# Column loads issued by SyncE before the edge loop, and the second layer norm's statistics taken tile by tile with roots by Newton steps

## The chip, the cores and the metric

The kernel runs on one core of a Trainium2 chip. The metric is device microseconds for one execution, as the median of several runs. PE is TensorE, DVE is VectorE, ACT is ScalarE, POOL is GpSimd and SP is SyncE. All five run their own instruction streams and meet only at semaphores.

## The reference

Four blocks on 2,500 nodes of 256 features and 80,000 typed edges, sorted by target. Each block normalises the rows of x and adds its result to x.

```python
x = x + L0_gnn(_layernorm(x), src, dst, edge_type_8, ...)   # relational graph layer
x = x + L0_ffn(_layernorm(x)[None], ...)[0]                 # gated feed-forward, top 1249 nodes of 2500
x = x + L1_gnn(_layernorm(x), edge_index, ...)              # two GIN layers with batch norm
x = x + L1_ffn(_layernorm(x)[None], ...)[0]                 # shared and expert MLPs

def _layernorm(x, axis=-1, eps=1e-05):
    m = jnp.mean(x, axis=axis, keepdims=True)
    v = jnp.var(x, axis=axis, keepdims=True)
    return (x - m) / jnp.sqrt(v + eps)

def L0_ffn(x, attention_mask, wr, br, w1, b1, w2, b2):      # shortened
    weights = (jnp.einsum('bsd,do->bso', x, wr) + br)[..., 0]
    _, idx = jax.lax.top_k(weights, k)                      # k = s // 2, kk = k - 1
    h = jax.nn.gelu(jnp.einsum('bkd,dh->bkh', sel, w1) + b1)
    y = (jnp.einsum('bkh,hd->bkd', h, w2) + b2) * w_sel[..., None]
    return processed + x                                    # y put at the chosen rows
```

## The kernel before

The nodes lie in 20 tiles of 125 rows (`NT`, `TP`), or 5 groups of 4 tiles (`G`, `TG`). X stays in SBUF all the time as `X[125, 20, 256]`. The schedule is written by hand: each engine has one stream of instructions, and semaphores tie them.

**Edge phase (97 to 870 us of the span).** The edges are visited in columns of 128, in 100 groups of 25 target nodes, five groups (lanes) to a tile. For each visit POOL gathers 128 normalised rows from DRAM into one of 17 ring slots (L513), DVE builds two one-hot matrices (L818, L820), and PE multiplies them with the gathered rows (L1567, L1572). SP relays each landed gather to PE in its own loop (L409). ACT evicts and writes the slot numbers for POOL. After the lane-1 group of a tile, `add_sum` on DVE adds the finished tile two places back to X (L830, from `bank[7]`, released by PE at L1600). The last two tiles are added after the loop.

**Second layer norm (870 to 935 us).** DVE makes `wr_rep` (L866, the gate weight repeated over columns) from `wr_col`. Then, group by group: `ln_stats` takes mean and variance (L599 `bn_stats`, L603 `bn_aggr`, L607, L608), POOL takes the root with one `pow` (L496, `ln_root`), `ln_apply` writes the normalised rows to the one buffer `nrm` (L616), and DVE adds them to X (L873). PE transposes `nrm` into banks 0 and 1 (L1476), ACT copies the banks to `XT` (L1168), PE multiplies `XT` with `wr_rep` into bank 2 (L1703), and ACT writes that, with the bias, to `WB` (L1332), one group after the other.

**Rank and feed-forward (from 935 us).** When `WB` is whole, DVE picks its diagonal (L897, L898) and counts for every node how many gates are larger (L907 to L914). Meanwhile PE starts the hidden layer (L1717), for which SP loads `w1`, `w2` and `b2` (L412 to L414) as soon as its relay loop has ended. The rest of the kernel follows.

Fifteen small column loads (`br_col`, `wr_col`, `b1_col`, `gin_col` and others, elements of 4 bytes) are issued by POOL (L528 to L538) behind its last gather; DVE, ACT and PE wait for all fifteen on `ld_small`. After the loads POOL runs `ln_root`, and then adds the identity to the adjacency counts `AT` (L549, L550).

Of the kernel before, what the change touches and what calls it, by code (L numbers as in the profile page):

```python
# [5 lines left out]
F32 = mybir.dt.float32  # L6
BF16 = mybir.dt.bfloat16
I32 = mybir.dt.int32
# [92 lines left out]
def gnn_ffn_kernel(nc, a, out, h_table, x_table):  # L101


    with ExitStack() as ctx:
        def sb(name, shape, dt=F32):
            return ctx.enter_context(nc.sbuf_tensor(name, shape, dt))
# [57 lines left out]
        rstd = sb("rstd", [TP, NT])  # L164
        br_col = sb("br_col", [P, 1])
# [61 lines left out]
        nrm = low.anew(4100).take(TG * D, TP).rearrange("p (t d) -> p t d", t=TG)  # L227

# [23 lines left out]
        WB = mid.take(N)  # L252
        w1 = mid.take(KD * H).rearrange("p (k n) -> p k n", k=KD)
        w2 = mid.take(HM * D).rearrange("p (k n) -> p k n", k=HM)
        wr_rep = mid.take(KD * P).rearrange("p (k n) -> p k n", k=KD)
        b2_rows = mid.take(D, TP)
        rank_tri = mid.take(TP, TP)
        low.anew()
        hT = low.take(HM * GN).rearrange("p (m n) -> p m n", m=HM)
        rank_tmp = [low.take(N // 4, TP, U8) for _ in range(2)]  # L260
        diag = hT[0:TP, 0:5, :].rearrange("p a n -> p (a n)")
# [68 lines left out]
        xr_ok = sem("xr_ok")  # L330
        limits_ok, pads_ok = sem("limits_ok"), sem("pads_ok")
# [44 lines left out]
        def _(sp):  # L376
# [25 lines left out]
            sp.dma_start(bias_row, a["L0_gnn_bias_param"].unsqueeze(0)).then_inc(ld_w0, 16)  # L402

# [54 lines left out]
        def _(pool):  # L458
# [47 lines left out]
            pool.wait_ge(rng_ok, 1)  # L506
# [20 lines left out]
            def col(dst, name, **kw):  # L527
                pool.dma_start(dst, a[name].rearrange("(m p) -> p m", **kw)).then_inc(ld_small, 16)  # L528
            col(b1_col[:, :], "L0_ffn_b1", p=P)
            for i, name in enumerate(("L1_gnn_g0", "L1_gnn_b0", "L1_gnn_b1a", "L1_gnn_g1", "L1_gnn_bt1",  # L530
                                      "L1_gnn_b2a", "L1_gnn_g2", "L1_gnn_bt2")):
                col(gin_col[:, i, :], name, p=P)
# [9 lines left out]
            with pool.Fori(0, G) as g:  # L542
                ln_root(g, 1)
# [1369 lines left out]
```

## Time and profile before

| | |
|---|---|
| time, median of 3 runs | 1611.19 us (1608.79 to 1613.02) |
| time of the profiled execution | 1606.15 us |
| its span | 1604.5 us |
| PE busy | 1343.2 us (84%) |
| DVE busy | 846.5 us (53%) |
| POOL busy | 604.7 us (38%) |
| ACT busy | 422.0 us (26%) |
| mean granted TensorE clock | 0.937 of full speed |

Busy shares are averages over stages with different limits. All later times are microseconds from the start of the span of this one profiled execution.

### The profile page before, as it was taken

What the parts mean: (1) busy time and instruction counts of PE and PEld (TensorE: products, weight loads), DVE (VectorE), ACT (ScalarE), POOL (GpSimd) and SP (SyncE); (2) the same over time, 40 slices, a digit from 0 to 9 for tenths busy, and PEclk for the clock granted to TensorE, in tenths of its full rate; (3) what the DMA queues carried; (4) which work ended last, traced back from release to release, by engine and by line L of the source; (5) the groups of instructions that cost most, each with busy time, mean ns of one, the idle gap of its engine ahead of it and who ended that gap; (6) DMA issues with size and microseconds to landing.
All of it is one profiled execution on the core that took longest, in us unless ns stands there. A gap on an engine that the chain in (4) does not pass through costs nothing.

```text
span 1604.5 us, 33379 instructions
## 1 busy us (share of the span) xinstructions
PE 1343.2 (84%) x5731; PEld 813.2 (51%) x5732; DVE 846.5 (53%) x2548; ACT 422.0 (26%) x1310; POOL 604.7 (38%) x651
## 2 busy tenths in 40 slices
PE   2778887788898799888986289894999789997998
PEld 1544554455565566556664156563444444445555
DVE  8567665665666566655662579625400330014755
ACT  2412222223233333333332122211100420014432
POOL 3267657777777677656566400000000000000000
PEclk7599999999999999999998699996999999999999
DMA  3434334444444444434345200001000000001000
GB/s 88 134 108 129 103 95 131 131 131 131 130 131 132 117 124 124 120 93 114 102 116 95 64 1 1 1 0 32 0 0 0 0 1 0 0 0 52 14 26 26
DMA packets 44123, 112.13 MB, mean 70 GB/s; under 512 B 11570, under 2 KB 24761, under 8 KB 44013
## 3 DMA queue, kind: packets, MB, share of 16 engines
q0 software_dynamic: 28224, 94.76, 21.9%
q1 hardware_dynamic: 15789, 16.15, 3.5%
q8 instruction: 39, 0.64, 0.2%
q14 instruction: 71, 0.58, 0.1%
HBM read 105.11 MB, written 5.76 MB: 69 GB/s over the span
## 4 chain that ended last, share of the span: by engine, by line
PE 45%; issue 30%; DVE 10%; DMA 4%; DVEq 4%; POOL 2%; ACTq 1%; ACT 1%; POOLq 0%; SPq 0%
PE bank L1572 15%; PE bank L1567 8%; DMA mid<-h_table,slots 4%; PE bank L1598 4%; PE bank L1844 3%; PE bank L1727 3%; DVEq L358 2%; DVE low L910 2%; DVE low L907 2%; PE bank L1717 2%; POOL mid L513 2%; PE bank L1825 1%; PE bank L1648 1%; PE bank L1879 1%; DVE stats L599 1%
## 5 line engine op out<-in xcount | busy, mean ns | idle before, releaser
L513 POOL DMA_INDIRECT mid<-h_table,slots x578 | 554.6, 960 | 279.5 <-ACT slots L1208 154.4
L1572 PE MATMUL bank<-mid,rows 128*100 x1424 | 439.8, 392 | 0.0
L818 DVE TENSOR_SCALAR mid<-rows,low 128x500 bf16<-128x500 uint16 x712 | 262.5, 369 | 262.3 <-PE bank L1567 172.5
L1567 PE MATMUL bank<-mid 128*128 128x500 bf16 x712 | 276.0, 388 | 96.6 <-SPq L409 48.9
L1572 PEld LDWEIGHTS bank<-mid,rows 128*100 128x100 f32 x1424 | 232.5, 172 | 97.0 <-issue 28.0
L1798 PE MATMUL bank<-adj,mid 125*128 (+1 forms) x1200 | 257.2, 376 | 10.4 <-DVE mid L990 9.8
L820 DVE SCALAR_TENSOR_TENSOR rows<-node_no,dst_of,low 128x100 f32 (+1 forms) x712 | 227.4, 319 | 21.2 <-PE bank L1572 6.7
L1208 ACT ACTIVATE slots<-src_of (+1 forms) x578 | 118.2, 205 | 324.4 <-PE bank L1572 246.7
L1798 PEld LDWEIGHTS bank<-adj,mid 125*128 (+1 forms) x1200 | 116.8, 97 | 150.3 <-DVE mid L990 10.1
L1567 PEld LDWEIGHTS bank<-mid 128*128 x712 | 70.3, 99 | 178.5 <-issue 147.9
L496 POOL TENSOR_TENSOR rstd<-veps,half 125x4 f32 (+1 forms) x20 | 20.2, 1010 | 323.4 <-DVE veps L607 323.4
L558 POOL TENSOR_TENSOR bn_rs<-bn_ve,half 128x2 f32<-128x2 f32 x3 | 2.1, 695 | 351.9 <-DVE bn_ve L963 351.9
L1045 DVE COPY rows<-bank 128x500 f32<-128x500 f32 x8 | 5.1, 674 | 211.2 <-PE bank L1798 211.2
L1727 PE MATMUL bank<-mid,low 128*125 128x256 f32 x320 | 70.7, 382 | 2.5 <-ACT low L1337 2.5
L1717 PE MATMUL bank<-rows,mid 128*128 (+1 forms) x160 | 68.3, 584 | 1.9 <-ACT low L1337 1.1
L1727 PEld LDWEIGHTS bank<-mid,low 128*125 128x125 f32 x320 | 60.2, 189 | 13.7 <-issue 3.3
L1476 PE MATMUL bank<-ident,low 125*128 125x125 f32 x120 | 19.0, 312 | 53.2 <-DVE low L616 50.8
L1376 ACT ACTIVATE rows<-bank 128x500 f32<-128x500 f32 x12 | 6.2, 588 | 217.0 <-PE bank L1798 217.0
L1233 ACT ACTIVATE adj<-bank 125x500 f32 (+1 forms) x99 | 60.2, 608 | 0.0
L1825 PE MATMUL bank<-low 128*125 128x256 f32 x160 | 43.4, 406 | 17.8 <-ACT low L1389 17.8
L1636 PE MATMUL bank<-adj 128*125 x140 | 40.2, 400 | 18.1 <-DVE adj L791 13.7
L1844 PE MATMUL bank<-adj 128*128 128x500 f32 x120 | 53.0, 591 | 0.0
(295 smaller groups left out, 1464.9 us busy)
## 6 DMA issues: line engine op xcount, KB each, us to landing
mid<-h_table,slots POOLq DMA_INDIRECT x578, 2.9
h_table<-adj SPq DMA_DIRECT2D x5, 560.0 KB
X<-in_x SPq DMA_DIRECT2D x5, 448.0 KB
out_dram<-X SPq DMA_DIRECT2D x5, 448.0 KB
mid<-in_L_ffn_w SPq DMA_DIRECT2D x2, 1024.0 KB
rows<-in_L_gnn_basis SPq DMA_DIRECT2D x1, 1024.0 KB
adj<-in_L_ffn_eW SPq DMA_DIRECT2D x1, 512.0 KB
adj<-in_L_ffn_eb SPq DMA_DIRECT2D x1, 500.0 KB
```

What stands on the lines that cost most here:

```text
L513: pool.indirect_dma_start(ring[:, u, :], None, h_table, bass.IndirectOffsetOnAxis(slots[:, u:u + 1], 0)).then_inc(gathered[u], 16)
L818: nc.vector.tensor_scalar(hot_key[:, base + u, :], key_win[:, deep, :], key_of[:, c], None, ALU.is_equal).then_inc(key_hot, 1)
L820: nc.vector.scalar_tensor_tensor(out=hot_rel[:, base + u, :].rearrange("p (b n) -> p b n", b=NB), in0=node_no[:, bass.ds(g * GP, GP)].unsq ...
L1208: nc.scalar.activation(slots[:, bass.ds(v % RING, 1)], src_of[:, col], ACT.Copy).then_inc(slot_ok, 1)
L1233: nc.scalar.activation(AT[:, :, bass.ds(g * GP, GP)], bank[deep][0:TP, 0:KEYS].rearrange("p (s n) -> p s n", n=GP), ACT.Copy, accum_out=ov ...
L1567: mm(bank[deep][:, 0:KEYS], ring_bytes[:, bass.ds(at[u] + 4 * D, 2 * P)].bitcast(BF16), hot_key[:, base + u, :], start=new and u == 0, sto ...
L1572: mm(bank[3 + deep][0:BW, 0:D], hot_rel[:, base + u, :], ring_bytes[:, bass.ds(at[u], 4 * D)].bitcast(F32), start=new and u == 0, stop=Tru ...
L1598: mm(bank[7][0:TP, 0:D], sums[odd][:, k, b, :], basis[:, b, k, :], start=(b == 0 and k == 0), stop=False, skip_group_check=True)
L1717: last = mm(bank[(m + 2) % 4][:, 0:GN], w1[:, k, m * P:(m + 1) * P], XT[:, k, bass.ds(g * GN, GN)], start=(k == 0), stop=(k == KD - 1))
L1727: last = mm(o, hT[:, m, j * TP:(j + 1) * TP], w2[:, m, :], start=(m == 0), stop=(m == HM - 1))
L1798: last = mm(bank[(5 * f + i) % 8][:, 0:GN], w, v, start=start and part == 0, stop=True, skip_group_check=True)
L1844: last = mm(bank[(5, 6)[m % 2]][:, 0:GN], w, pT3[:, k, :], start=(k == 0), stop=(k == KD - 1))
```

## The change

- The fifteen column loads move from POOL's queue, behind the last gather, to SP's queue, behind the load of the graph layer's weights and ahead of SP's relay loop. The constants `tri` and `earlier` on POOL move ahead of the gather loop.
- `add_sum` also takes the statistics of its tile: `bn_stats`, `bn_aggr` and a copy into `mv1[125, 20, 2]`, each behind a wait on the one before.
- After the last tile DVE works out all 20 reciprocal roots at once: a first guess from the bits of the variance and four Newton steps, 20 small operations of 125x20, each but one waiting for the one before. POOL's `pow` leaves this norm.
- Normalised rows go in turn to two buffers, `nrm` and `nrm_odd`, and the transposes in turn to banks 0, 1 and 4, 5. PE and ACT run one group ahead: the transposes of group g stand before the gate multiplication of group g-1. The loops over groups are written out.
- `WB` moves behind the ring's space in the area `mid`, and `w1` and `w2` move to its start; `wr_rep` and `rank_tri` move to the area `low`.

```diff
@@ SP @@
             sp.dma_start(bias_row, a["L0_gnn_bias_param"].unsqueeze(0)).then_inc(ld_w0, 16)
+            def col(dst, name, **kw):
+                sp.dma_start(dst, a[name].rearrange("(m p) -> p m", **kw)).then_inc(ld_small, 16)
+            col(b1_col[:, :], "L0_ffn_b1", p=P)
...
+            sp.dma_start(br_col[:, :], a["L0_ffn_br"].partition_broadcast(P)).then_inc(ld_small, 16)
             sp.wait_ge(rng_ok, 1)
@@ POOL, behind the gather loop @@
-            def col(dst, name, **kw):
-                pool.dma_start(dst, a[name].rearrange("(m p) -> p m", **kw)).then_inc(ld_small, 16)
...
-            with pool.Fori(0, G) as g:
-                ln_root(g, 1)
@@ DVE, add_sum @@
                 nc.vector.tensor_tensor(xt, xt, bank[7][0:TP, 0:D], ALU.add).then_inc(agg_read, 1)
+                dve.wait_ge(agg_read, t + 2)
+                dve.sem_inc(dve_passed, 1)
+                nc.vector.bn_stats(stats[:, 0, :], xt).then_inc(st_ok, 1)
+                dve.wait_ge(st_ok, t + 1)
+                dve.wait_ge(mv_ok, t + 1)
+                dve.sem_inc(dve_passed, 1)
+                nc.vector.bn_aggr(mv[:, 0, :], stats[:, 0, :]).then_inc(aggr_ok, 1)
+                dve.wait_ge(aggr_ok, t + 1)
+                nc.vector.tensor_copy(mv1[:, bass.ds(t, 1), :].rearrange("p a n -> p (a n)"), mv[:, 0, :]).then_inc(mv_ok, 1)
@@ DVE, behind the last add_sum @@
-            ln_stats(0, 1)
-            with dve.Fori(0, G - 1) as g:
-                order.enter(g, LN_STEPS + 1)
-                ln_stats(g + 1, 1)
-                normalise_rows(g)
...
+            link(nc.vector.tensor_scalar(veps1[:, :], mv1[:, :, 1], EPS, None, ALU.add))
+            link(nc.vector.tensor_scalar(bits[:, :], veps1[:, :].bitcast(I32), 1, None, ALU.logical_shift_right))
+            link(nc.vector.tensor_scalar(guess[:, :], bits[:, :], -1.0, float(0x5f3759df), ALU.mult, ALU.add))
+            y = guess[:, :].bitcast(F32)
+            for step in range(4):
+                link(nc.vector.tensor_tensor(root[:, :], y, y, ALU.mult))
+                link(nc.vector.tensor_tensor(root[:, :], root[:, :], veps1[:, :], ALU.mult))
+                link(nc.vector.tensor_scalar(root[:, :], root[:, :], -0.5, 1.5, ALU.mult, ALU.add))
...
+            link(nc.vector.tensor_copy(means[:, :], mv1[:, :, 0]))
             dve.wait_ge(ld_small, 16 * 15)
             for k in range(KD):
                 nc.vector.tensor_scalar(wr_rep[:, k, :], ones[:, :], wr_col[:, k:k + 1], None, ALU.mult).then_inc(wr_ok, 1)
...
+            for g in range(G):
+                x_complete = normalise_rows(g)
@@ PE @@
-            with pe.Fori(0, G) as g:
-                ln_transposes(g, 1, g * KD + KD * G)
...
+            turn_rows(0)
+            for g in range(1, G):
+                turn_rows(g)
+                gate_rows(g - 1)
+            gate_rows(G - 1)
```

On DVE, in the edge loop, at the lane behind which `add_sum` stands (L842 ends the lane's work, L818 is the first one-hot of the next lane), the stream before reads:

```order
L842 TENSOR_SCALAR rows<-rows 128x500
L828 ISA
L830 ISA [waits agg_ok]
L830 TENSOR_TENSOR X<-X,bank 125x256
L367 REGISTER_ALU
L367 ISA
L838 ISA [waits win_ok]
L818 ISA [waits key_used]
L818 TENSOR_SCALAR mid<-rows,low 128x500
```

and now (L835 is the same addition, L823 the same one-hot):

```order
L856 TENSOR_SCALAR rows<-rows 128x500
L833 ISA
L835 ISA [waits agg_ok]
L835 TENSOR_TENSOR X<-X,bank 125x256
L836 REGISTER_ALU
L838 BN_STATS stats<-X 125x6 [waits agg_read]
L842 BN_AGGR mv<-stats 125x2 [waits st_ok,mv_ok]
L844 ISA [waits aggr_ok]
L844 COPY mv<-mv 125x2
L374 REGISTER_ALU
L374 ISA
L852 ISA [waits win_ok]
```

Three chained operations stand between the addition and the next lane's first one-hot.

On PE, behind the edge loop, one turn of the loop over groups reads before (L1476 transposes, L1703 gate multiplication):

```order
L1473 ISA [waits ln_nrm]
L1476 MATMUL bank<-ident,low 128x125 [waits ln_ev]
L1476 MATMUL bank<-ident,low 128x125 x7
L1700 REGISTER_ALU
L1701 REGISTER_ALU [waits ln_ev]
L1703 ISA [waits wb_ok]
L1703 MATMUL bank<-rows,mid 128x500
```

and now the start of the written-out stretch (L1745 transposes, L1753 gate multiplication):

```order
L1745 MATMUL bank<-ident,low 128x125 [waits ln_nrm,wr_ok]
L1745 MATMUL bank<-ident,low 128x125 x7
L1745 MATMUL bank<-ident,low 128x125 [waits ln_nrm]
L1745 MATMUL bank<-ident,low 128x125 x7
L1753 MATMUL bank<-rows,low 128x500 [waits wb_ok,ln_ev]
L1753 MATMUL bank<-rows,low 128x500
L1745 MATMUL bank<-ident,low 128x125 [waits ln_ev,ln_nrm]
```

The second group's transposes now stand between the first group's transposes and its gate multiplication.

## Rows read from the trace of the kernel before

**Rows 1.** Timeline of DVE, 869 to 936 us: start, duration, engine, line, operation [idle before].

```profile
869.78 0.42 DVE L830 TENSOR_TENSOR X<-X,bank 125x256 f32<-125x256 f32 x1 [5.47 <-PE bank L1600]
...
896.13 0.48 DVE L866 TENSOR_SCALAR mid<-ones,wr_col 128x128 f32<-128x128 f32 x2 [25.93 <-DMA br_col<-in_L_ffn_br]
...
901.91 1.38 DVE L616 TENSOR_SCALAR low<-X,means,rstd 125x256 f32 x4 [0.29 <-DVE means L608]
903.33 1.22 DVE L873 TENSOR_TENSOR X<-X,low 125x1024 f32 x1
...
917.46 5.43 DVE L616 TENSOR_SCALAR low<-X,means,rstd 125x256 f32 x4 [0.28 <-DVE means L608]
...
935.47 2.76 DVE L897 TENSOR_TENSOR low<-mid,ident 125x2500 f32<-125x2500 f32 x1 [0.91 <-ACT mid L1332]
```

**Rows 2.** Timeline of PE, same stretch; transposes L1476, gate multiplications L1703.

```profile
903.43 1.92 PE L1476 MATMUL bank<-ident,low 125*128 125x125 f32 x8 [33.69 <-DVE low L616]
906.78 3.57 PE L1703 MATMUL bank<-rows,mid 128*128 x4 [1.43 <-ACT rows L1168]
910.19 1.02 PE L1476 MATMUL bank<-ident,low 125*128 125x125 f32 x8
...
932.32 1.94 PE L1703 MATMUL bank<-rows,mid 128*128 x4 [1.42 <-ACT rows L1168]
```

**Rows 3.** Busy time by stretch: PE, PEld, DVE, ACT, POOL, granted clock, DMA share, GB/s.

```profile
900.00:905.00 5.00, 1.57 (x8) 1.54 (x8) 4.41 (x16) 0.00 (x0) 1.20 (x2) 0.50 0.00 0
...
910.00:920.00 10.00, 5.94 (x25) 3.06 (x23) 8.86 (x29) 4.16 (x7) 3.77 (x3) 1.00 0.00 0
```

**Rows 4.** Line L513, POOL's gathers: count, min/median/max ns, first and last start.

```profile
L513 POOL DMA_INDIRECT mid<-h_table,slots x578: 940/946/1324, 72.1 to 878.7; - x193
```

**Rows 5.** Line L409, SP's relay of landed gathers: columns as in group 4.

```profile
L409 SPq EVENT_SEMAPHORE  x578: 17/17/17, 75.5 to 886.9; - x193
```

**Rows 6.** Timeline of SP's queue: start, duration of the issue.

```profile
49.69 1.48 SPq L400 DMA_DIRECT2D rows<-in_L_gnn_basis  x1
...
887.13 0.37 SPq L412 DMA_DIRECT2D mid<-in_L_ffn_w  x1
```

**Rows 7.** Lines L599 and L603, the statistics of one tile: columns as in group 4.

```profile
L599 DVE BATCH_NORM_STATS2 stats<-X x80: 397/409/428, 21.5 to 1558.2; 125x6 f32 x48, 125x6 f32<-125x256 f32 x32
...
L603 DVE BATCH_NORM_AGGREGATE mv<-stats x80: 147/149/183, 23.0 to 1559.0; 125x2 f32<-125x6 f32 x80
```

**Rows 8.** Timeline of DVE, two small operations, the second waiting for the first.

```profile
1099.98 0.16 DVE L966 TENSOR_TENSOR bn_ms<-bn_mv,bn_sc 128x2 f32<-128x2 f32 x1
1100.18 0.16 DVE L967 TENSOR_TENSOR bn_bi<-gin_col,bn_ms 128x2 f32<-128x2 f32 x1
```

**Rows 9.** Timeline of POOL: the identity's addition to the adjacency counts.

```profile
918.21 4.53 POOL L549 TENSOR_TENSOR adj<-adj,ident 125x2375 bf16<-125x2375 bf16 x1
```

**Rows 10.** Timeline of ACT: copies to `XT` (L1168), gates to `WB` (L1332).

```profile
905.48 1.07 ACT L1168 ACTIVATE rows<-bank 128x500 f32 x2 [34.92 <-PE bank L1476]
910.47 0.68 ACT L1332 ACTIVATE mid<-bank,br_col 128x500 f32 x1 [3.92 <-PE bank L1703]
```

**Rows 11.** Busy time by stretch, where the weights' load ends; columns as in group 3.

```profile
897.00:898.00 1.00, 0.00 (x0) 0.00 (x0) 0.92 (x3) 0.00 (x0) 0.00 (x0) 0.50 0.04 11
```

**Rows 12.** Timelines of DVE and PE around `add_sum` of two tiles in the edge phase.

```profile
658.28 0.42 DVE L830 TENSOR_TENSOR X<-X,bank 125x256 f32 x1
658.98 0.37 DVE L818 TENSOR_SCALAR mid<-rows,low 128x500 bf16<-128x500 uint16 x1 [0.28 <-issue]
...
660.18 0.38 PE L1567 MATMUL bank<-mid 128*128 128x500 bf16 x1
...
769.46 0.42 DVE L830 TENSOR_TENSOR X<-X,bank 125x256 f32 x1 [0.76 <-PE bank L1600]
```

**Rows 13.** Busy time by stretch in the edge phase; columns as in group 3.

```profile
250.00:480.00 230.00, 188.43 (x840) 120.85 (x839) 141.90 (x478) 67.08 (x290) 174.28 (x183) 0.98 0.47 131
```

**Rows 14.** Line L818, DVE's first one-hot of a visit: columns as in group 4.

```profile
L818 DVE TENSOR_SCALAR mid<-rows,low x712: 335/351/599, 92.0 to 857.9; 128x500 bf16<-128x500 uint16 x178
```

More of the change, by code:

```diff
@@ L251, in gnn_ffn_kernel @@
         mid.anew()
-        WB = mid.take(N)
         w1 = mid.take(KD * H).rearrange("p (k n) -> p k n", k=KD)
         w2 = mid.take(HM * D).rearrange("p (k n) -> p k n", k=HM)
-        wr_rep = mid.take(KD * P).rearrange("p (k n) -> p k n", k=KD)
         b2_rows = mid.take(D, TP)
-        rank_tri = mid.take(TP, TP)
+        WB = mid.anew(RING * ROW).take(N)
         low.anew()
@@ L260, in gnn_ffn_kernel @@
         rank_tmp = [low.take(N // 4, TP, U8) for _ in range(2)]
+        wr_rep = low.take(KD * P).rearrange("p (k n) -> p k n", k=KD)
+        rank_tri = low.take(TP, TP)
         diag = hT[0:TP, 0:5, :].rearrange("p a n -> p (a n)")
@@ L1328, in _, with take_rows, take_gates @@
             act.wait_ge(ld_small, 16 * 15)
-            with act.Fori(0, G) as g:
-                ln_copy(g, 1, lambda k: XT[:, k, bass.ds(g * GN, GN)])
-                act.wait_ge(wb_mm, g + 1)
-                nc.scalar.activation(WB[:, bass.ds(g * GN, GN)], bank[2][:, 0:GN], ACT.Identity, bias=br_col[:, :]).then_inc(wb_ok, 1)
+            def take_rows(g):
+                act.wait_ge(ln_t, g + (G + 2))
+                for k in range(KD):
+                    nc.scalar.activation(XT[:, k, g * GN:(g + 1) * GN], bank[4 * (g % 2) + k][:, 0:GN], ACT.Copy).then_inc(ln_ev, 1)
+            def take_gates(g):
+                act.wait_ge(wb_mm, g + 1)
+                nc.scalar.activation(WB[:, g * GN:(g + 1) * GN], bank[2][:, 0:GN], ACT.Identity, bias=br_col[:, :]).then_inc(wb_ok, 1)
+            take_rows(0)
+            for g in range(1, G):
+                take_rows(g)
+                take_gates(g - 1)
+            take_gates(G - 1)
             with act.Fori(0, G) as g:
@@ L1697, in _, with turn_rows, gate_rows @@
             pe.wait_ge(wr_ok, KD)
-            with pe.Fori(0, G) as g:
-                ln_transposes(g, 1, g * KD + KD * G)
-                pe.wait_ge(ln_ev, g * KD + (KD * G + KD))
+            def turn_rows(g):
+                pe.wait_ge(ln_nrm, g * TG + (NT + TG))
+                if g > 1:
+                    pe.wait_ge(ln_ev, (G + g - 1) * KD)
+                for k in range(KD):
+                    for j in range(TG):
+                        last = nc.tensor.transpose(bank[4 * (g % 2) + k][:, j * TP:(j + 1) * TP],
+                                                   (nrm, nrm_odd)[g % 2][:, j, k * P:(k + 1) * P], ident[0:TP, 0:TP])
+                last.then_inc(ln_t, 1)
+            def gate_rows(g):
+                pe.wait_ge(ln_ev, (G + g + 1) * KD)
                 pe.wait_ge(wb_ok, g + 1)
                 for k in range(KD):
-                    last = mm(bank[2][:, 0:GN], wr_rep[:, k, :], XT[:, k, bass.ds(g * GN, GN)], start=(k == 0), stop=(k == KD - 1))
+                    last = mm(bank[2][:, 0:GN], wr_rep[:, k, :], XT[:, k, g * GN:(g + 1) * GN], start=(k == 0), stop=(k == KD - 1))
                 last.then_inc(wb_mm, 1)
+            turn_rows(0)
+            for g in range(1, G):
+                turn_rows(g)
+                gate_rows(g - 1)
+            gate_rows(G - 1)
             pe.wait_ge(over_max_ok, 1)
```

74 lines of the change are left out of this document (46 added, 28 removed).

## The prediction, on record before the changed kernel ran

> **What bounds the kernel now.** I read the busy time by stretch first, then the chain of waits, then the timelines of the stretch around 870 us. PE ends the edge phase just before 869.78, when the last tile's addition starts on DVE; call that moment A. The rank starts at 935.47, so 65.7 us lie between them. DVE's timeline says what they are [rows 1]. For 25.93 us DVE waits for the last of the column loads: POOL issues them only behind its last gather, which starts at 878.7 [rows 4], 9 us after A: the last gathers only fill up the ring. Then 39 us are the norm itself, in which PE, DVE and ACT take turns. One stall inside it is easy to miss: four L616 take 5.43 us in place of 1.38 [rows 1], while POOL adds the identity to the counts for 4.53 us from 918.21 [rows 9]. DVE and POOL do not run these two side by side; the later one waits. PE's matmuls cost half there or double: before 910 the granted clock is 0.50 (1.2 GHz) after a long idle time, behind it 1.00 (2.4 GHz) [rows 3]; eight transposes take 1.92 or 1.02 us, a gate multiplication 3.57 or 1.94 [rows 2].
>
> From the rank on nothing changes, and DVE's count carries the next 70 us, so a rank that starts earlier by x moves the end by x. I count the time from A to the rank, then add what the edge phase pays.
>
> **The column loads on SP: nothing.** The last load of the graph weights takes 1.48 us to issue at 49.69, and two issues follow [rows 6]. SP has no work until the first landing at 75.5 [rows 5]. The trace has no load of 4-byte elements on SP's queue. Its issue lies between nothing and that of the weights' load, the longest near it: 15 x 1.48 = 22.2 us. From about 54 us on that ends at 76, half a microsecond past the first landing. If this cover were gone, each microsecond more would delay the relay to PE by one. I take nothing, and 0.5 at the upper end. POOL's constants move into its idle time ahead of the first gather at 72.1 [rows 4]: nothing.
>
> **From A to the rank, new.** All offsets are from A.
> - Last tile: addition 0.42 [rows 1], `bn_stats` 0.41, `bn_aggr` 0.15 [rows 7], copy 0.16 like other two-column operations [rows 8], three waits of some 0.1 (an estimate between the 0.04 behind L966 and twice that for a register's work): 1.45.
> - 20 operations of 125x20 in a chain. Two-column ones follow each other at 0.20 [rows 8]; at 20 columns I take the same, and keep 0.25 as the upper end. 4.0, so 5.45.
> - `wr_rep` 0.48 [rows 1]: 5.95. Its loads have landed long ago.
> - Per group DVE needs 1.38 + 1.22 = 2.60 [rows 1]. Group 0 is normalised at 7.3, group 1 at 9.9.
> - PE is at the half clock then, as it is today after such a pause. Transposes of group 0: 7.45 to 9.4; of group 1: 10.05 to 12.0; gate multiplication of group 0: 12.0 to 15.55 [rows 2]. ACT's 1.07 for the copies [rows 10] fits in between.
> - POOL's last gather ends at 878.7 + 0.95 = 879.6 [rows 4], which is 9.9. With neither loads nor roots behind it, it goes straight to its 4.53 us addition [rows 9]: 10.0 to 14.5. DVE's normalising of group 2, due at 11.1, is held until then and done at 15.9. So today's stall is not removed, it moves; but PE is busy until 15.55 with cold work, and only 0.5 us of it shows.
> - From 16.0 at the full clock a group costs 1.02 + 1.94 = 2.96 on PE; three of them end at 24.9. The last gate multiplication waits until ACT has read bank 2 (0.68 [rows 10] and two handovers, 0.9) and ends at 27.7.
> - From there to the rank today: 932.32 + 1.94 = 934.26 to 935.47 [rows 1, 2], 1.2. Rank at 28.9.
>
> So 65.7 - 28.9 = 36.8 us are saved. Next in line would be the feed-forward weights: SP asks for them at 887.13 [rows 6], when the ring has emptied, which the change does not touch, and their transfer is over at 898 [rows 11], at 28.2. PE needs them at 28.5. That wait is ready to take over, but costs nothing yet; and the rank on DVE does not need them.
>
> Bounds of this part: with no stall at POOL's addition 27.8. With the half clock to the end, the three groups cost 5.49 each and the last multiplication 3.57: 38.1, 9 us worse. With 0.25 per small operation, 1 us worse.
>
> A rule bears on the stall. The row shows an operation with one tensor input held for 4.5 us; whether X's addition (L873, two inputs in SBUF) would be held too, no row shows. The Trainium skill, "SBUF — State Buffer", section "Who interferes with whom", says that VectorE and GpSimd share one pair of ports under an exclusive lock, and that an operation with two SBUF inputs contends as well. By it POOL would start behind group 1's addition, at 11.2, and the sum would be 1.2 us more at most; the sum here goes by the row.
>
> **What the edge phase pays.** Per tile, `bn_stats`, `bn_aggr` and the copy stand ahead of the next lane's one-hots. Today the next one-hot starts 0.70 us after the addition [rows 12]. Now the copy starts 1.3 after it, and the one-hot again 0.70 behind the copy, as the sequencer has the same work to do in between: 1.3 us later. What waits for it is PE's next group, and behind PE the ring's slots. In the tile at 658 the one-hot is done at 659.35 and PE uses it at 660.18 [rows 12]: 0.83 to spare, less a handover of 0.14. So PE loses 1.3 - 0.7 = 0.6 us there. Not everywhere: from 250 to 480 POOL issues 183 gathers in 230 us [rows 13], one per 1.26 us, and as one takes 0.95 of that without a break longer than its own sequencer's, the gathers are the bound, and a late PE costs nothing. From 740 on DVE is ahead by a whole group: it waits itself for the tile's sum, 0.76 us at 769.46 [rows 12]. Between them lie some eight tiles: 8 x 0.6 = 4.8; part of that will vanish in waits for landings. I take 4. The last tile but one costs nothing, since DVE waits 5.47 us for the last [rows 1]. Bounds: nothing, and 18 x 1.3 = 23 if PE has no slack in any tile.
>
> **The sum.** -36.8 + 4 = -33 us. The profiled execution took 1606.15 with a span of 1604.5; the median of the runs is 1611.19, 0.3% more. About 0.3%, 5 us, is what a measurement of this kernel can tell from no change. So the profiled one should come to 1573, the median to 1578.
>
> **Rivals.**
> - *The statistics are paid in full.* DVE and PE go in lockstep in every tile, and all 18 tiles in the loop pay 1.3 us: 23 us. For it: DVE is busy 142 of 230 us and PE 188 [rows 13], with one-hots made only a few visits ahead. Against: the spare times above. Result: 1611 - 37 + 23 = 1597. Chance 0.12.
> - *The norm stays slow.* PE works in short pieces, the clock stays at 0.50 for most of the stretch, or the weights come late. For it: today the clock came back only after 6.6 us of work [rows 2, 3]. Against: PE's work from 10.05 to 15.55 has no gap. Result: 5 to 9 us more, 1583 to 1587 with the edge phase as above. Chance 0.13.
> - *DVE held at every tile by POOL (slower).* The 5.43 us row shows DVE held for the length of a POOL instruction. A gather is one of 0.94 [rows 4]; if the new copy, or a statistic, were held behind a gather in every tile, 1.3 becomes up to 2.25, and with no slack in PE 18 tiles cost 40 us: 1611 - 37 + 40 = 1614. It decides at 37 / 18 = 2.05 us per tile. Against: the one-hot L818 runs all through the gathers, and not one of 712 took longer than 0.60 [rows 14]. Chance 0.03. The Trainium skill, "SBUF — State Buffer", section "Who interferes with whom", counts copies among the operations that take the shared ports, and gathers issued by GpSimd as in need of them; the trace shows it for L549, not for gathers.
> - *The change doesn't do what it says.* The wait for columns only gives way to the wait for the weights, which end at 28.2. It would take a transfer that ends 5 us later to show at all. Chance 0.02, and then about 1583.
>
> **How the numbers follow.** The forecast, 1578, has 0.70; its own range, with the edge phase between 0 and 8 and the rank between 27.8 and 32, is 1573 to 1586, or 1571 with the spread of runs. To leave out no more than 2 in 10 the range must take in the slow norm and much of the fully paid statistics: 1571 to 1594. Faster by over 0.3% holds the forecast, the second and fourth rivals and nearly all of the first: 0.94. Within 0.3%: 0.03, the first rival with a slow norm on top. Slower: 0.03.
>
> **What the profile after would show.** Right: no wait for `br_col` on DVE; `wr_rep` some 6 us after the last addition; one L887 group of 5 us instead of 1.4 beside POOL's L554; from last addition to rank 28 to 32 us; SP's fifteen issues over by 76; the last addition at 870 to 878. Wrong, if the last addition comes after 885 (edge phase), if PE waits for landings more than today, or if the rank starts more than 36 us after the last addition; then the row that PE waits on tells which rival it was.

## The result and the profile after

The changed kernel takes 1590.36 us (median of 4 runs, 1587.25 to 1592.91), the kernel before 1610.27 us on the same chip: ratio 0.9874, 95% interval 0.9847 to 0.9900. A second trial gave 1593.23 us and 0.9882 (0.9849 to 0.9916). The forecast of 1578 us was too good: its range, 1571 to 1594, holds the time, but of 33 us forecast about 20 came.

The profiled execution has a span of 1585.6 us. The two moments on which the prediction rests stand in DVE's timeline (last addition L835, statistics L838 to L844, roots from L893, `wr_rep` L910, normalising L887, rank L927):

```profile
882.32 0.42 DVE L835 TENSOR_TENSOR X<-X,bank 125x256 f32<-125x256 f32 x1 [4.09 <-PE bank L1641]
882.89 0.43 DVE L838 BATCH_NORM_STATS2 stats<-X 125x6 f32<-125x256 f32 x1
...
883.91 0.18 DVE L893 TENSOR_SCALAR veps<-mv 125x20 f32<-125x20 f32 x1
...
888.39 0.51 DVE L910 TENSOR_SCALAR low<-ones,wr_col 128x128 f32<-128x128 f32 x2
888.82 1.52 DVE L887 TENSOR_SCALAR low<-X,means,rstd 125x256 f32<-125x256 f32 x4
...
891.52 6.19 DVE L887 TENSOR_SCALAR low<-X,means,rstd 125x256 f32<-125x256 f32 x4
...
914.63 2.76 DVE L927 TENSOR_TENSOR low<-mid,ident 125x2500 f32<-125x2500 f32 x1 [0.89 <-ACT mid L1366]
```

From the last addition A to the rank it is 32.3 us, in place of 65.7 [rows 1]: 33.4 us gained. But A itself comes at 882.32 in place of 869.78, 12.5 us later. The rank is thus 20.8 us earlier and the end 18.9.

Inside the 32.3 us one row stands out: group 1's four normalisations take 6.19 us, those of group 0 1.52. The second of the four, by itself, takes nearly all of it:

```profile
891.84 5.14 DVE L887 TENSOR_SCALAR low<-X,means,rstd 125x256 f32<-125x256 f32 x1
```

POOL's timeline shows its last gather and its addition to the counts (L554) beside it, and PE's timeline the price (transposes L1745, gate multiplications L1753, flag L1762, hidden layer L1773):

```profile
891.14 1.28 POOL L545 DMA_INDIRECT mid<-h_table,slots  x1 [0.30 <-issue]
892.43 4.39 POOL L554 TENSOR_TENSOR adj<-adj,ident 125x2375 bf16<-125x2375 bf16 x1
```

```profile
890.49 1.90 PE L1745 MATMUL bank<-ident,low 125*128 125x125 f32 x8 [8.20 <-DVE low L887]
897.76 1.93 PE L1745 MATMUL bank<-ident,low 125*128 125x125 f32 x8 [5.37 <-DVE low L887]
899.48 2.86 PE L1753 MATMUL bank<-rows,low 128*128 128x500 f32 x4
902.18 1.02 PE L1745 MATMUL bank<-ident,low 125*128 125x125 f32 x8
903.21 1.91 PE L1753 MATMUL bank<-rows,low 128*128 128x500 f32 x4
...
911.53 1.92 PE L1753 MATMUL bank<-rows,low 128*128 128x500 f32 x4 [0.86 <-ACT mid L1366]
913.37 0.19 PE L1762 MATMUL bank<-ones,over_max 125*1 125x1 f32 x2
914.21 6.97 PE L1773 MATMUL bank<-rows,mid 128*128 128x500 f32 x16 [0.65 <-ACT mid L1366]
```

PE stands still for 5.37 us between the first two groups. From 902 on a group takes it 2.77 us without a gap, up to the last gate multiplication, and the hidden layer waits for ACT's gates, not for its weights.

SP's queue holds the fifteen column issues in a row; first and last:

```profile
53.87 0.98 SPq L412 DMA_DIRECT2D b_col<-in_L_ffn_b  x1
...
64.91 0.47 SPq L422 DMA_DIRECT2D br_col<-in_L_ffn_br  x1
```

They are over ten microseconds ahead of the first landing, and no engine waits for `br_col` any more.

Where the 12.5 us ahead of A go is seen at one tile. DVE's timeline around the addition of tile 8, then PE's (first one-hot L823, its matmul L1608):

```profile
604.19 0.42 DVE L835 TENSOR_TENSOR X<-X,bank 125x256 f32 x1
604.76 0.43 DVE L838 BATCH_NORM_STATS2 stats<-X 125x6 f32 x1 [0.15 <-DVE X L835]
605.37 0.18 DVE L842 BATCH_NORM_AGGREGATE mv<-stats 125x2 f32<-125x6 f32 x1 [0.18 <-DVE stats L838]
605.69 0.38 DVE L844 COPY mv<-mv 125x2 f32 x1
606.39 0.35 DVE L823 TENSOR_SCALAR mid<-rows,low 128x500 bf16<-128x500 uint16 x1 [0.32 <-issue]
```

```profile
605.92 0.34 PE L1627 MATMUL bank<-ident,low 100*128 100x100 f32 x2
606.93 0.38 PE L1608 MATMUL bank<-mid 128*128 128x500 bf16 x1 [0.68 <-DVE mid L823]
```

The one-hot starts 2.20 us after the addition, 1.50 more than before [rows 12], and PE waits 0.68 us for it, as it did not before. Six additions in a row, from 573 to 728 us, show such a wait (0.63 and 0.20, 0.68, 0.68, 0.34 and 0.73, 0.64, 0.68 us): 4.6 us in all. A second loss shows in the busy time by stretch, here 594.5 to 597.5 us (PE, PEld, DVE, ACT, POOL, granted clock, DMA share, GB/s):

```profile
594.50:597.50 3.00, 3.00 (x9) 1.78 (x8) 1.09 (x4) 0.41 (x2) 2.36 (x3) 0.50 0.44 122
```

PE is busy throughout at a granted clock of 0.50 (1.2 GHz), behind a pause of 1.96 us that it makes once in a tile. The same happens near 625 and 656 us, behind pauses of 2.56 and 2.70 us. The kernel before has no such spell between 565 and 678 us, though it makes the same pauses: 1.66, 2.61 and 2.70 us.

### The profile page after: what moved, and what is told of

Read it like the earlier page. It is cut to its first block, busy times and chain, and to the rows that moved or that the text cites. A ratio compares the mean times of both kernels' runs of the same rounds, so it can differ in the third digit from the quotient of the medians.

```text
span 1585.6 us, 33291 instructions
## 1 busy us (share of the span) xinstructions
PE 1348.1 (85%) x5731; PEld 814.3 (51%) x5732; DVE 859.6 (54%) x2578; ACT 421.9 (27%) x1310; POOL 590.5 (37%) x631
## 4 chain that ended last, share of the span: by engine, by line
PE 46%; issue 30%; DVE 11%; DMA 5%; DVEq 3%; POOL 2%; ACTq 1%; ACT 1%; POOLq 0%; SPq 0%
PE bank L1613 15%; PE bank L1608 8%; DMA mid<-h_table,slots 5%; PE bank L1639 4%; PE bank L1900 3%; PE bank L1783 3%; DVE low L940 2%; POOL mid L545 2%; DVE low L937 2%; PE bank L1773 2%; PE bank L1881 1%; PE bank L1689 1%; PE bank L1935 1%; DVEq L365 1%; PE bank L1627 1%
## 5 line engine op out<-in xcount | busy, mean ns | idle before, releaser
L823 DVE TENSOR_SCALAR mid<-rows,low 128x500 bf16<-128x500 uint16 x712 | 263.2, 370 | 250.3 <-PE bank L1608 156.4
L1608 PE MATMUL bank<-mid 128*128 128x500 bf16 x712 | 276.6, 388 | 102.2 <-SPq L430 63.6
L825 DVE SCALAR_TENSOR_TENSOR rows<-node_no,dst_of,low 128x100 f32 (+1 forms) x712 | 227.2, 319 | 20.5 <-PE bank L1613 5.5
L1854 PEld LDWEIGHTS bank<-adj,mid 125*128 (+1 forms) x1200 | 116.4, 97 | 149.5 <-DVE mid L1020 10.1
L1608 PEld LDWEIGHTS bank<-mid 128*128 x712 | 70.5, 99 | 189.1 <-issue 159.1
L517 POOL TENSOR_TENSOR rstd<-veps,half 125x4 f32 (+1 forms) x15 | 15.2, 1012 | 309.5 <-DVE veps L612 309.5
L1773 PE MATMUL bank<-rows,mid 128*128 (+1 forms) x160 | 68.3, 584 | 1.8 <-ACT low L1377 1.2
L1677 PE MATMUL bank<-adj 128*125 x140 | 41.1, 410 | 17.0 <-DVE adj L796 13.1
L1377 ACT ACTIVATE low<-bank,b_col 128x500 f32<-128x500 f32 x40 | 26.8, 677 | 99.3 <-PE bank L1773 99.2
```

What stands on the lines that cost most here:

```text
L823: nc.vector.tensor_scalar(hot_key[:, base + u, :], key_win[:, deep, :], key_of[:, c], None, ALU.is_equal).then_inc(key_hot, 1)
L825: nc.vector.scalar_tensor_tensor(out=hot_rel[:, base + u, :].rearrange("p (b n) -> p b n", b=NB), in0=node_no[:, bass.ds(g * GP, GP)].unsq ...
L1608: mm(bank[deep][:, 0:KEYS], ring_bytes[:, bass.ds(at[u] + 4 * D, 2 * P)].bitcast(BF16), hot_key[:, base + u, :], start=new and u == 0, sto ...
L1773: last = mm(bank[(m + 2) % 4][:, 0:GN], w1[:, k, m * P:(m + 1) * P], XT[:, k, bass.ds(g * GN, GN)], start=(k == 0), stop=(k == KD - 1))
L1854: last = mm(bank[(5 * f + i) % 8][:, 0:GN], w, v, start=start and part == 0, stop=True, skip_group_check=True)
```

## The experiments

All times are read as above. "Edge phase" is the time from the first tile's addition to the last one's, "rest" that from the rank to the end of the span; ratios are to the kernel before in the same trial.

| kernel | edge phase | last addition to rank | rest | time, ratio (interval) |
|---|---|---|---|---|
| before | 572.6 | 65.7 | 669.0 | |
| changed | 583.7 | 32.3 | 670.9 | 1590.36, 0.9874 (0.9847 to 0.9900) |
| changed, second trial | 585.7 | 32.9 | 675.5 | 1593.23, 0.9882 (0.9849 to 0.9916) |
| columns alone | 572.5 | 46.1 | 675.0 | 1594.16, 0.9888 (0.9857 to 0.9919) |
| statistics behind the loop | 572.8 | 39.3 | 671.0 | 1586.88, 0.9847 (0.9813 to 0.9881) |
| POOL's addition later | 583.2 | 28.2 | 675.8 | 1584.71, 0.9824 (0.9794 to 0.9853) |
| statistics alone | 585.6 | 65.5 | 670.0 | 1624.13, 1.0073 (1.0045 to 1.0101) |
| `bn_stats` alone in the loop | 577.2 | 33.0 | 670.8 | 1583.89, 0.9807 (0.9789 to 0.9825) |
| statistics behind the one-hots | 577.8 | 32.3 | 670.8 | 1582.62, 0.9814 (0.9792 to 0.9835) |
| statistics in the waits, POOL later | 576.1 | 26.7 | 670.7 | 1576.30, 0.9771 (0.9756 to 0.9787) |
| the same, second trial | 572.3 | 26.5 | 670.5 | 1571.28, 0.9748 (0.9725 to 0.9770) |
| roots by POOL's `pow` | 588.7 | 37.0 | 674.5 | 1598.28, 0.9900 (0.9884 to 0.9917) |
| statistics twice | 595.3 | 33.6 | 671.5 | 1598.58, 0.9906 (0.9878 to 0.9935) |

**Columns alone.** The kernel before, with the column loads on SP and the memory areas of the changed kernel; the two constants stayed where they were.

```diff
@@ POOL, behind the gather loop @@
-                pool.dma_start(dst, a[name].rearrange("(m p) -> p m", **kw)).then_inc(ld_small, 16)
...
@@ SP, ahead of the relay loop @@
+                sp.dma_start(dst, a[name].rearrange("(m p) -> p m", **kw)).then_inc(ld_small, 16)
...
```

> The kernel before with only the column loads on SP's queue (with the two constants and the memory areas that this needs); statistics, roots and the order of the norm stay as before. My theory: the wait of 25.93 us for the last column load goes, but not all of it is gained, because POOL's root for group 0 stands behind POOL's last gather, which ends some 10 us after the last addition; from there on the norm takes what it took before (901.91 to 935.47 is 33.6 us). So the rank starts about 44 us after the last addition in place of 65.7, and the kernel takes 21 to 22 us less (1589). The edge phase ends where it ended before, within 1.5 us. Rival: the wait for columns is worth its whole 25.93 us (1585), the roots on POOL cost nothing, and all that the other parts add is eaten by the edge phase. Second rival: the fifteen issues on SP delay the first landings, and the last addition comes 1 us or more later.

The edge phase is unchanged, and the rank comes 19.6 us sooner after the last addition, not 25.93. The last addition itself is 2.2 us later, which is the second rival's sign. But the first addition is 2.3 us later too, and SP's load of the graph weights, which stands ahead of the fifteen issues, is 1.5 us late already (51.20 in place of 49.69 [rows 6]); so the issues are not what delays most of it. DVE's timeline says why the gain is smaller than the wait (L607 waits for POOL's root of group 0):

```profile
877.36 0.38 DVE L603 BATCH_NORM_AGGREGATE mv<-stats 125x2 f32<-125x6 f32 x4
883.89 0.17 DVE L607 TENSOR_SCALAR veps<-mv 125x4 f32<-125x4 f32 x1 [6.16 <-POOL rstd L508]
```

The wait for columns gives way to one of 6.16 us for POOL's queue, which is still at its gathers and, behind them, at the two constants and the root. This one edit moves the time as much as the whole change.

**Statistics behind the loop.** The changed kernel with all 20 statistics in one batch behind the last addition.

```diff
@@ DVE, add_sum @@
...
-                nc.vector.bn_stats(stats[:, 0, :], xt).then_inc(st_ok, 1)
...
@@ DVE, behind the last add_sum @@
...
+            for t in range(NT):
+                nc.vector.bn_stats(st20[:, t, :], X[:, t, :]).then_inc(st_ok, 1)
...
+            for t in range(NT):
+                nc.vector.bn_aggr(mv1[:, t, :], st20[:, t, :]).then_inc(mv_ok, 1)
```

> The changed kernel with the statistics taken out of add_sum; all 20 are taken in one batch behind the last addition (20 x 0.41 + 20 x 0.15 = 11.2 us on DVE). My theory (the statistics in the loop are what makes the last addition come 12.5 us later): the last addition returns to 870 to 872, and the rank starts 42 to 46 us after it (32.3 + 9.8, and up to 4.4 more if POOL's addition holds a statistic), so that the time is 0 to 3 us above the changed kernel's. Rival (the loss in the edge phase has another cause, such as the phase of the gathers or of the clock, or the column loads): the last addition stays at 880 to 883, and the time is 10 to 14 us above the changed kernel's.

The last addition returns to 871.12: the loss ahead of it is the statistics'. The batch takes only 8.2 us, as 20 `bn_stats` without waits between them run in 6.63; so the rank comes 39.3 us after the last addition, less than the 42 to 46 expected, and the time is not above the changed kernel's. And POOL's addition now meets another victim, one small operation of the roots (DVE, then POOL):

```profile
880.17 0.18 DVE L894 TENSOR_SCALAR bits<-veps 125x20 int32<-125x20 int32 x1
880.38 4.94 DVE L895 TENSOR_SCALAR guess<-bits 125x20 int32<-125x20 int32 x1
```

```profile
880.88 4.39 POOL L555 TENSOR_TENSOR adj<-adj,ident 125x2375 bf16<-125x2375 bf16 x1
```

**POOL's addition later.** The changed kernel with one wait more.

```diff
+            pool.wait_ge(over_max_ok, 1)
             pool.tensor_tensor(own, own, ident16[0:TP, 0:TP].unsqueeze(1).to_broadcast([TP, NT - 1, TP]), ALU.add).then_inc(at_ok, 1)
```

> The changed kernel, with POOL's addition of the identity to the counts held until DVE has finished its normalising (one wait ahead of it), so that it runs while DVE waits 6.5 us for PE. My theory (group 1's normalising is held 4.4 us by that addition, and PE's idle 5.37 us behind it lies on the path): group 1's four normalisations take 1.4 us in place of 6.19, PE's pause behind the first transposes shrinks from 5.4 to about 1, and the rank starts 28 to 29 us after the last addition in place of 32.3, 3.5 to 4 us less in all (1586.5). Rival: something else is late next (PE at the half clock for longer, or the addition now holds another operation on DVE), and the rank starts where it does now.

The theory holds: from the last addition to the rank 28.2 us in place of 32.3. DVE's group 1 and PE's second transposes:

```profile
892.63 1.37 DVE L888 TENSOR_SCALAR low<-X,means,rstd 125x256 f32<-125x256 f32 x4
```

```profile
894.06 1.93 PE L1746 MATMUL bank<-ident,low 125*128 125x125 f32 x8 [0.56 <-DVE low L888]
895.78 3.55 PE L1754 MATMUL bank<-rows,low 128*128 128x500 f32 x4
```

In its profile the gain is eaten behind the rank (675.8 in place of 670.9); the times, 0.9824 against 0.9874, point the same way as the theory, though the intervals overlap.

**Statistics alone.** The kernel before with the statistics in `add_sum`, unused.

```diff
                 nc.vector.tensor_tensor(xt, xt, bank[7][0:TP, 0:D], ALU.add).then_inc(agg_read, 1)
...
+                nc.vector.bn_stats(stats[:, 0, :], xt).then_inc(st_ok, 1)
...
+                nc.vector.bn_aggr(mv[:, 0, :], stats[:, 0, :]).then_inc(aggr_ok, 1)
...
```

> The kernel before with the three statistics operations in add_sum as in the changed kernel, and nothing else; their results are not used, the norm takes its own statistics as before. My theory (the statistics hold DVE about 1.3 us in each tile, and PE loses part of that in the tiles where it has no slack): the last addition comes 9 to 12 us later than 869.78, mostly lost between 575 and 745 us, and the time is 9 to 12 us above before (ratio 1.006 to 1.0075). By the working of the prediction it would be 4 us (1.0025). Rival (the loss in the changed kernel has another cause): the last addition at 869 to 872, ratio 1.000.

11.6 us slower in the median, 13.1 in the edge phase. Of these 10.5 us arise between the additions of tiles 7 and 13, as in the changed kernel (10.8).

**`bn_stats` alone in the loop.** The changed kernel; `bn_aggr` and the copy leave the loop.

```diff
-                nc.vector.bn_stats(stats[:, 0, :], xt).then_inc(st_ok, 1)
-                dve.wait_ge(st_ok, t + 1)
...
-                nc.vector.bn_aggr(mv[:, 0, :], stats[:, 0, :]).then_inc(aggr_ok, 1)
...
+                nc.vector.bn_stats(st20[:, bass.ds(t, 1), :].rearrange("p a n -> p (a n)"), xt).then_inc(st_ok, 1)
...
```

> The changed kernel with only bn_stats left in add_sum, each tile into a place of its own and with nothing behind it waiting for it; the 20 bn_aggr run behind the last addition (20 x 0.07 = 1.4 us in the run with the batch). The next lane's one-hot is then held about 0.7 us in place of 1.3. My theory (PE has 0.4 to 0.7 us to spare behind each addition, what goes beyond is lost, and the extra half-clock spells follow from PE's pause there): the last addition comes 0 to 3 us later than with the statistics out of the loop (871 to 874), no half-clock spells at 594, 625 and 656, time near 1581. Rival (what costs is that there is a statistic at all in the loop, or its reading of X, not how long it holds the one-hot): the last addition at 876 to 883.

The edge phase loses 4.7 us in place of 11.1. Of PE's waits behind the six additions from 573 to 728 us one is left, of 0.23 us: they shrink with the hold, as the theory says. But it also said that the half-clock spells follow from these waits, and the spells at 624 and 655 us are still there. The last addition, 877.09, lies in the rival's range; less the later start of this profile (2.6 us at the first addition) it would be 874.5, between the two ranges.

**Statistics behind the one-hots.** The same three operations, behind the next lane's first two pairs of one-hots.

```diff
                 hots(g, first, deep, 0)
+                if lane % JT == 2 and not (isinstance(tile, int) and lane < 2 * JT):
+                    tile_stats(tile + (lane // JT - 2))
...
```

> The changed kernel with the same three operations per tile, but moved behind the next lane's first two pairs of one-hots. DVE does the same work and waits as often; PE has two visits in hand while it does. My theory (the loss is PE's wait for the first one-hot of the lane): the last addition returns to 871 to 873, the time to 1579 to 1581. Rival (DVE's time in the loop is what counts, wherever it lies, since DVE and PE go in lockstep): the last addition stays at 880 to 883, time 1588 to 1592.

DVE's timeline at tile 10 (addition L835, one-hot L823, `bn_stats` L841):

```profile
665.80 0.40 DVE L835 TENSOR_TENSOR X<-X,bank 125x256 f32 x1
666.36 0.35 DVE L823 TENSOR_SCALAR mid<-rows,low 128x500 bf16<-128x500 uint16 x1 [0.16 <-issue]
...
667.39 0.43 DVE L841 BATCH_NORM_STATS2 stats<-X 125x6 f32 x1
```

The same work costs 5.2 us in place of 11.1, so the place counts for about half of the loss, and the rival, that DVE's time counts wherever it lies, falls. The last addition, 877.87, still misses both ranges, as spells at 624, 655 and 685 us stay. Between the additions of tiles 7 and 13 this profile loses 4.3 us and spends 6.8 us more than the kernel before at the half clock, which is 3.4 us of PE's work.

**Statistics in the waits, POOL later.** No statistics in the loop; those of tiles 0 to 8 ahead of the last addition but one, of 9 to 18 ahead of the last, and POOL's addition held as above.

```diff
...
+            tile_stats(0, 9)
             add_sum(NT - 2)
+            tile_stats(9, NT - 1)
             add_sum(NT - 1)
+            tile_stats(NT - 1, NT)
```

> Both lessons together: no statistics in the loop; those of tiles 0 to 8 and of 9 to 18 are taken in DVE's two waits of 5.2 and 5.5 us ahead of the last two additions (some 4 us of work in each), and POOL's addition to the counts is held until DVE has finished normalising. If the theory of the lost time is whole, the last addition is at 871, the rank 28 to 29 us behind it (899 to 900), which is 15 us ahead of the changed kernel's: 1575, ratio to before 0.976 to 0.980. Rival: the feed-forward weights, for which SP asks at about 889 and which land some 11 us later, become the bound, or POOL's later addition holds the rank, and 2 to 5 us of it do not show.

This is the fastest version: 0.9771, and 0.9748 in a second trial. The rank comes 26.7 and 26.5 us after the last addition, sooner than the 28 to 29 expected; the granted clock is back at 1.00 some 13 us after the last addition, with POOL's addition later alone only after 16. In the second trial's DVE timeline the statistics fit into the waits, about 1 us of each still left:

```profile
860.29 3.04 DVE L872 BATCH_NORM_STATS2 st<-X 125x6 f32<-125x256 f32 x9
...
865.52 0.42 DVE L837 TENSOR_TENSOR X<-X,bank 125x256 f32<-125x256 f32 x1 [0.99 <-PE bank L1648]
866.08 3.36 DVE L872 BATCH_NORM_STATS2 st<-X 125x6 f32<-125x256 f32 x10
...
871.41 0.42 DVE L837 TENSOR_TENSOR X<-X,bank 125x256 f32<-125x256 f32 x1 [1.05 <-PE bank L1648]
```

But in the first trial's profile the edge phase lost 3.5 us with no statistics in it, at 0.50 near 623, 654 and 684 us. Hence the second trial.

> The kernel with the statistics in DVE's two waits once more, to see whether the half-clock spells at 622.8, 653.5 and 684.2 us of its first profile, with no statistics in the loop, belong to this kernel or to the one execution. If to the execution: they lie elsewhere or are missing, and the last addition is between 871 and 876 with the losses in other tiles or none. If to the kernel: the same spells at the same places, the last addition at 875.6 again. The time 1574 to 1578 by either.

It lost nothing, and the time, 1571.28 us, is below the 1574 to 1578 expected. The busy time by stretch, where the first trial had 0.50 (above: the first trial at 623 to 626, below: the second at 624 to 627):

```profile
623.00:626.00 3.00, 2.78 (x7) 1.75 (x8) 1.92 (x7) 0.61 (x3) 2.24 (x3) 0.50 0.53 151
```

```profile
624.00:627.00 3.00, 3.00 (x15) 1.84 (x13) 2.43 (x9) 0.00 (x0) 2.39 (x3) 1.00 0.50 131
```

The pause of PE just ahead is the same in both, first trial and second:

```profile
623.22 0.60 PE L1615 MATMUL bank<-mid 128*128 128x500 bf16 x1 [2.61 <-DVE mid L825]
```

```profile
622.14 0.38 PE L1615 MATMUL bank<-mid 128*128 128x500 bf16 x1 [2.61 <-DVE mid L825]
```

So these spells belong to an execution, and can come without the statistics and without a longer pause. They also give their price: between the additions of tiles 7 and 13 the first trial spends 6.8 us more than the kernel before at the half clock, 3.4 us of PE's work, and loses 3.4 us.

**Roots by POOL's `pow`.** The changed kernel, with one `pow` for all 20 tiles.

```diff
@@ DVE @@
-            for step in range(4):
-                link(nc.vector.tensor_tensor(root[:, :], y, y, ALU.mult))
...
@@ POOL, behind the gather loop @@
+            pool.wait_ge(ln_var, 2 * G)
+            pool.tensor_tensor(rstd[:, :], veps1[:, :], half[0:TP, 0:1].to_broadcast([TP, NT]), ALU.pow).then_inc(ln_rstd, G)
```

> The changed kernel with one pow on POOL for all 20 tiles in place of the Newton steps on DVE. My theory: POOL's queue is the cost of pow, not the operation: it stands behind the last gather, 10 us after the last addition, so the roots come at 10.5 to 11 us in place of 6.0, POOL's addition to the counts starts right behind and holds DVE's first normalising for 4.4 us; the rank starts 35 to 38 us after the last addition in place of 32.3, and the time is 3 to 6 us above the changed kernel's. Rival: the held addition costs the same 4 us wherever it falls and PE waits for it anyway, so that the rank starts within 1.5 us of the changed kernel's, and the Newton steps bring nothing.

37.0 us to the rank, 4.7 more than with Newton steps; the ratio is 0.9900. POOL's timeline, then DVE's:

```profile
894.75 0.95 POOL L545 DMA_INDIRECT mid<-h_table,slots  x1 [0.30 <-issue]
895.72 3.57 POOL L550 TENSOR_TENSOR rstd<-veps,half 125x20 f32<-125x20 f32 x1
899.27 4.36 POOL L556 TENSOR_TENSOR adj<-adj,ident 125x2375 bf16<-125x2375 bf16 x1
```

```profile
899.33 5.50 DVE L889 TENSOR_SCALAR low<-X,means,rstd 125x256 f32<-125x256 f32 x4 [9.28 <-POOL rstd L550]
```

Of DVE's wait of 9.28 us POOL's queue is the larger part, 5.7, as expected, but the operation itself is not free: 3.57 us at 125x20. That theory was half right.

**Statistics twice.** The chain run twice in every tile, the second result unused.

```diff
                 nc.vector.tensor_copy(mv1[:, bass.ds(t, 1), :].rearrange("p a n -> p (a n)"), mv[:, 0, :]).then_inc(mv_ok, 1)
+                dve.wait_ge(mv_ok, t + 2)
...
+                nc.vector.bn_stats(stats[:, 1, :], xt).then_inc(st2_ok, 1)
...
```

> The changed kernel with the chain of three statistics operations run twice in every tile (the second result is not used). My theory (what is lost per tile is how far the held one-hot goes past the time that PE has to spare, 1.3 less 0.4): a hold of 2.8 us in place of 1.3 loses 1.4 us more in each of the six tiles from 575 to 745 us that lose already, and in some tiles before 480 or after 745 that had room for 1.3 but not for 2.8. The last addition comes 10 to 20 us later than the changed kernel's (892 to 902), ratio 0.993 to 1.000. Rival (the loss is a step that comes once PE is late at all, with the half-clock spells that follow from it, and does not grow with the hold): 882 to 887, ratio 0.987 to 0.990.

The edge phase loses 22.7 us, about twice as much. PE's waits behind the additions of tiles 8 and 9 are 2.11 and 1.93 us in place of 0.68 each, so they grow with the hold:

```profile
611.88 0.52 PE L1620 MATMUL bank<-mid 128*128 128x500 bf16 x1 [2.11 <-DVE mid L825]
...
644.08 0.38 PE L1620 MATMUL bank<-mid 128*128 128x500 bf16 x1 [1.93 <-DVE mid L825]
```

The last addition, 894.98, lies where the theory put it. The half-clock spells do not grow with the waits: there are three between 575 and 700 us, four in the changed kernel. The time is 5.4 us above the changed kernel's of the same trial; the ratio, 0.9906, is less than the 0.993 to 1.000 expected.

**The changed kernel again.**

> The changed kernel once more. If the 11 us that the edge phase lost are the statistics' and the half-clock spells' of its tiles, the last addition lies between 880 and 888 again, with the steps behind each addition from 600 to 745 us of 0.7 to 1.0 us; what differs from the first profile is the number of half-clock spells. If it is chance of one execution, it lies anywhere from 871 on.

The last addition came at 885.51, with the edge phase 13.1 us longer. The five profiles with the chain once in every tile lose 10.6, 11.1, 13.1, 13.1 and 16.1 us, the five without statistics in the loop -0.2 to 0.2 and once 3.5.

From the last addition to the rank it is 32.9 us, about the same, but POOL's addition starts 8.1 us after the last addition here, in place of 10.1, and it is the fourth operation of group 0 that is held. PE then waits ahead of its first transposes (DVE, POOL, PE):

```profile
893.03 5.14 DVE L887 TENSOR_SCALAR low<-X,means,rstd 125x256 f32<-125x256 f32 x1
```

```profile
893.64 4.38 POOL L554 TENSOR_TENSOR adj<-adj,ident 125x2375 bf16<-125x2375 bf16 x1
```

```profile
898.32 1.90 PE L1745 MATMUL bank<-ident,low 125*128 125x125 f32 x8 [12.85 <-DVE low L887]
```

## Why the prediction was right and where it was wrong

The end comes 18.9 us earlier in place of 33: from A to the rank 3.4 us less are gained than summed, the edge phase pays 7.1 more, and the start and the stretch behind the rank add 1.4 and 1.9. The time lies outside the forecast's own range, 1573 to 1586. It lies in the full range only because that had been stretched for two rivals, of which neither came; that part is luck.

- **Column loads on SP: nothing.** Right for what it counted: 11.5 us of issues, over well ahead of the first landing, and an unchanged edge phase with the columns alone. The later start, below, is not in it.
- **From A to the rank: 28.9.** Measured 32.3 and 32.9. The step that failed is the one at POOL's addition, which by the sum holds group 2 and shows with only 0.5 us. POOL's addition starts 10.1 us after A, as worked out (10.0). Group 1 should have been normalised by then, at 9.9, but the chain on DVE is 0.6 to 0.8 us longer than summed (statistics 1.59 in place of 1.45; roots and means 4.48 in place of 4.0; group 0's normalising 1.52 in place of 1.38), so group 1 is caught and PE, with one group's transposes done, waits 5.37 us. A margin of 0.1 us between two sums of estimates was taken for certain. By the starts in the traces it would hardly have been enough even on time: in six profiles the held operation starts 0.50 to 0.73 us ahead of POOL's addition, and by the sum group 1's last starts about 0.5 us ahead. In the second trial POOL's addition came sooner still and caught group 0. Without the stall the sum gives 28.4, its 28.9 less the 0.5 that shows; how it comes to the bound of 27.8 it does not show. With POOL's addition later 28.2 were measured. That DVE and POOL take turns there is what the Trainium skill, "SBUF — State Buffer", section "Who interferes with whom", calls an exclusive lock; the trace agrees, with 6.19, 4.94 and 5.50 us in three kernels for the DVE operations beside POOL's addition, the held one ending within 0.2 us of it each time.
- **The edge phase pays 4.** It pays 11.1, 13.1 when run again: the term that was mis-sized most. The last addition, at 882.3 and 885.5, is past the 870 to 878 named as a sign of being right, the second time also past the 885 named as a sign of being wrong. The mechanism was right: a held one-hot, PE's wait above its slack, a loss from 573 us on and none ahead of it, though PE waits 0.40 to 0.73 us behind the five additions from 396 to 543 us too. The direct part too: six waits with 4.6 us in all, against eight tiles of 0.6 less something. What the sum lacked is the clock. Between the additions of tiles 7 and 13, where 10.8 us are lost, the changed kernel spends 20.5 us at the half clock, the kernel before 10.2: that is 5.1 us of PE's work. Waits and clock leave about 1 us there that I can't assign. Behind tile 13 another 1.0 us is lost; when run again 3.2, with spells near 852 and 879 us that the first profile does not have.
- **What brings the spells is open.** All five profiles with the chain once in every tile have three or four between 575 and 700 us; of the five without statistics in the loop four have one and one has three. But PE's waits are not shown to bring them: with `bn_stats` alone the waits are nearly gone and two spells stay, with the statistics twice the waits are three times as long and there are three, and of the changed kernel's pauses ahead of the spells only the first is longer than in the kernel before, by 0.3 us. So how much of the 5 us is the statistics' doing and how much the execution's is not shown.
- **From the rank on nothing changes.** Right to a few us: the rest takes 669.0 to 671.5 us in nine profiles and 674.5 to 675.8 in four, whatever the edit. Between 1200 and 1500 us the four spend 20 to 24 us at the half clock, the others 14 to 17.
- **The start.** All eleven profiles with the columns on SP have the first addition 1.1 to 3.0 us later, the kernel with the statistics alone has not. Of this 1.5 to 1.8 us are there at POOL's first gather (73.6 to 73.9 in place of 72.1), and the prediction had no term for it (last section).
- **The rivals.** Statistics paid in full: no, 11 to 13 us, not 23. Norm slow: no, the clock is 1.00 from 902 on, 19 us after A in place of 16. (In the kernel before it was not 1.00 for good behind 910, as the prediction read it: from 924 to 930 it was 0.50 again.) DVE held by gathers in every tile: no; the hold is 1.5 us, as the chain's own length makes it. Weights: no, PE waits for ACT's gates.

So the account is: the columns alone bring 19.6 us up to the rank. Roots, order and statistics together bring 13.8 more there, of which the edge phase takes back 11 to 13 with the statistics in it: the full change is no faster than its first part within the measurement.

## What to carry to other kernels

Work moved from a bare stretch into a busy loop is paid where it stands between a producer and the engine that waits for it: put it behind the first pieces that the consumer needs, or into a wait that the profile already shows, and check there that the wait is longer than the work. When a wait on a queue is removed, look at what else stands on that queue (here the roots, and an addition that locks DVE out), since it moves up to the place that has come free. Where two chains on engines that exclude each other come within a microsecond, cost both orders.

## What the runs showed of the hardware

- Even a small operation of DVE is held until POOL's addition is over: 4.94 us for 125x20 beside POOL's 4.39, in place of 0.18. So DVE and POOL do not meet only at semaphores.
- The later one by the profile's starts is not always the one that waits. In the kernel before the held operation starts 0.22 us behind POOL's addition; in the changed kernel it starts 0.59 us ahead of it, and by its usual 0.41 us would have been over.
- How two operations beside each other come out can differ between kernels whose code is the same there. DVE's conversion of the edge list at the start, of before and then of after:

```profile
7.49 0.92 DVE L638 CAST adj<-adj 125x640 f32<-125x640 int32 x1 [1.08 <-DMA adj<-in_src]
```

```profile
6.76 3.01 DVE L643 CAST adj<-adj 125x640 f32<-125x640 int32 x1 [0.37 <-DMA adj<-in_src]
```

  Before, a small fill on POOL beside it takes 0.45 us; after, the fill takes 0.10 and DVE's conversion 3.01. The next DVE step ends 2.3 us later. All profiles with the columns on SP are of the second kind; why, no run tells.
- POOL's `pow` on 125x20 takes 3.57 us, eight times what one bf16 addition over 125x125 takes there (0.43).
- 20 `bn_stats` without waits between them run at 0.33 us each; singly one takes 0.41 [rows 7].
